# A graph attention stage: other places for the spreading, the one-hot matrices and the inverse root

## The diff under test

In the first hop the one-hot matrices `hot_t` are made by GpSimd ahead of its gathers instead of by VectorE; VectorE's three steps of the inverse root go behind the scores of the next round, its masks go to the end of the round, and ScalarE scales the rows first in a round instead of last. In the second hop TensorE's list puts `spread` between the two halves of the sums, `look_up` behind both `turn_chances`, and holds 12 fillers instead of 24.

```diff
--- before.py
+++ after.py
@@ -1835,6 +1835,8 @@
                     if octet.after(2):
                         sp.wait_ge(s["masked"], octet.number - 1)
                         sp.sem_inc(s["passed"], 1)
+                        sp.wait_ge(s["hot"], octet.number - 1)
+                        sp.sem_inc(s["passed"], 1)
                     sp.dma_start(row[:, octet.both, :], node_rows[bass.ds(octet.item, OCT), :].partition_broadcast(P))\
                         .then_inc(in_row[octet.half], 16)
 
@@ -1963,15 +1965,28 @@
                                        guarded[:, octet.half, 0:own_pe].unsqueeze(2).broadcast_to([P, own_pe, P]), ALU.mult)\
                         .then_inc(s["diag"], 1)
 
+                def find_nodes(octet):
+                    pool.wait_ge(in_row[octet.half], (octet.lap + 1) * 16)
+                    pool.sem_inc(s["passed"], 1)
+                    if octet.after(2):
+                        pool.wait_ge(s["looked"], octet.number - 1)
+                        pool.sem_inc(s["passed"], 1)
+                    pool.tensor_scalar(hot_t[:, octet.both, :], row[:, octet.both, :], c.item_id[:, 0:1], None, ALU.is_equal)\
+                        .then_inc(s["hot"], 1)
+
                 fixed = TILES // HOP
                 hops = load_hops(pool, graph)
                 for n in range(2 * fixed + 3):
+                    if not last_hop:
+                        find_nodes(Octet(0, n))
                     gather_fixed(Octet(0, n))
                     if own_pe and n > 0:
                         diagonals(Octet(0, n - 1))
                 pool.sem_inc(s["index_copied"], 2 * (2 * fixed + 3))
                 with pool.Fori(fixed, hops) as g:
                     for n in range(2):
+                        if not last_hop:
+                            find_nodes(Octet(g, n + 3))
                         gather(Octet(g, n + 3))
                         if own_pe:
                             diagonals(Octet(g, n + 2))
@@ -1991,8 +2006,9 @@
                     if o.after(2):
                         pass_wait(dve, s, s["looked"], o.number - 1)
                         pass_wait(dve, s, s["e_done"], o.number - 1)
-                    dve.tensor_scalar(hot_t[:, o.both, :], row[:, o.both, :], c.item_id[:, 0:1], None, ALU.is_equal)\
-                        .then_inc(s["hot"], 1)
+                    if last_hop:
+                        dve.tensor_scalar(hot_t[:, o.both, :], row[:, o.both, :], c.item_id[:, 0:1], None, ALU.is_equal)\
+                            .then_inc(s["hot"], 1)
                     dve.tensor_scalar(mask[:, o.both, :], row[:, o.both, :], c.item_id[:, 0:1], MASK, ALU.not_equal, ALU.mult)\
                         .then_inc(s["masked"], 1)
                     dve.tensor_tensor(kind[:, o.both, :],
@@ -2121,11 +2137,8 @@
                              (lambda o: inv2.weigh(dve, o), 0), (lambda o: inv2.improve(dve, o), 0), (square, 1),
                              (weigh, 1), (shift_bias, 0), (improve, 1)]
                 else:
-                    steps = [(find_nodes, 3), (find_slots, 1), (scores, 2)]
-                    steps += [(guard, 1), (part(add_self, 0), 1)] if not own_pe else []
-                    steps += [(part(add_up, 0), 1),
-                             (maximum, 2), (part(add_self, 1), 1), (part(add_up, 1), 1), (have_square, 1), (square, 1), (weigh, 1),
-                             (improve, 1)]
+                    steps = [(scores, 2), (square, 0), (weigh, 0), (improve, 0), (guard, 1), (part(add_self, 0), 1), (part(add_up, 0), 1),
+                             (maximum, 2), (part(add_self, 1), 1), (part(add_up, 1), 1), (find_nodes, 3), (find_slots, 2), (have_square, 1)]
                 run_octets(dve, graph, steps)
 
             @block.scalar
@@ -2176,9 +2189,9 @@
                              (part(chances, 0), 2), (part(chances, 1), 2), (lambda o: measure(o, 4, 4), 1), (decay, 2),
                              (lambda o: inv.guess(act, w.shift, o), 1), (part(take_chances, 0), 2), (part(take_chances, 1), 2), (apply, 0)]
                 else:
-                    steps = [(lambda o: measure(o, 0, 3), 1), (part(chances, 0), 2), (part(chances, 1), 2), (decay, 2),
-                             (part(take_chances, 0), 2), (lambda o: measure(o, 3, 5), 1), (part(take_chances, 1), 2),
-                             (lambda o: inv.guess(act, w.shift, o), 1), (part(scale_rows, 0), 1), (part(scale_rows, 1), 1)]
+                    steps = [(part(scale_rows, 0), 0), (part(scale_rows, 1), 0), (lambda o: measure(o, 0, 3), 1), (part(chances, 0), 2),
+                             (part(chances, 1), 2), (decay, 2), (part(take_chances, 0), 2), (lambda o: measure(o, 3, 5), 1),
+                             (part(take_chances, 1), 2), (lambda o: inv.guess(act, w.shift, o), 1)]
                 run_octets(act, graph, steps)
 
             @block.tensor
@@ -2275,11 +2288,10 @@
                     keep_busy(pe, c, ps_g[:, 0, 0:TILES + 1], n)
 
                 if last_hop:
-                    steps = [(find_slots, 3), (find_own, 1), (part(own_rows, 0), 1), (part(aggregate, 0), 1), (part(own_rows, 1), 1)]
-                    steps += [(part(own_rows, 2), 1), (part(aggregate, 1), 1), (part(aggregate, 2), 1), (part(own_rows, 3), 1)] if not own_dve else [
-                              (part(aggregate, 1), 1), (part(aggregate, 2), 1)]
-                    steps += [(spread, 2), (part(aggregate, 3), 1), (part(fill, 16), 2), (part(turn_chances, 0), 2), (look_up, 3),
-                             (part(fill, 4), 2), (part(turn_chances, 1), 2), (part(fill, 4), 2)]
+                    steps = [(find_slots, 3), (find_own, 1), (part(own_rows, 0), 1), (part(aggregate, 0), 1), (part(own_rows, 1), 1),
+                             (part(aggregate, 1), 1), (spread, 2), (part(own_rows, 2), 1), (part(aggregate, 2), 1), (part(own_rows, 3), 1),
+                             (part(aggregate, 3), 1), (part(fill, 6), 2), (part(turn_chances, 0), 2), (part(fill, 2), 2),
+                             (part(turn_chances, 1), 2), (look_up, 3), (part(fill, 4), 2)]
                 else:
                     steps = [(find_slots, 3)]
                     steps += [(find_own, 1), (part(own_rows, 0), 1), (part(own_rows, 1), 1)] if own_pe else []
```

## The program it belongs to

```
def agg(x):
    a_input = jnp.concatenate([x[head], x[tail]], axis=-1)
    e = jnp.sum((a_input @ fc_w.T + fc_b) * rel_e, axis=-1)
    e = jnp.where(e > 0, e, 0.2 * e)
    m = jax.ops.segment_max(e, head, num_segments=N)
    ex = jnp.exp(e - jax.lax.stop_gradient(m)[head])
    denom = jax.ops.segment_sum(ex, head, num_segments=N)
    w = ex / denom[head]
    agg_emb = jax.ops.segment_sum(x[tail] * w[:, None], head, num_segments=N)
    return agg_emb + x
x = entity_emb
for _ in range(n_hops):                       # n_hops = 2
    x = agg(x)
    norm = jnp.maximum(jnp.linalg.norm(x, axis=-1, keepdims=True), 1e-12)
    x = x / norm
```

## Baseline

| | before |
|---|---|
| time, median of 3 runs | 6923.41 us (6919.42 to 6923.83) |
| profiled execution | 6923.74 us |
| its span | 6922.0 us |
| mean granted TensorE clock | 0.929 |
| busy: TensorE matmul / VectorE / ScalarE / GpSimd | 89% / 75% / 61% / 57% |
| indirect gathers of both hops (L1926) | 408 + 408, busy 413.5 + 414.4 us |

### One profiled run, no edit

One profiled execution on the slowest core, in us unless ns is written; L12 is line 12 of the kernel. 1 busy time (PEld: TensorE's weight loads), 2 busy tenths in 40 slices (PEclk: granted clock), 3 DMA queues, 4 the chain that ended last, 5 costly groups with the idle time before them and its releaser, 6 DMA issues. The chain is left out here.

```text
span 6922.0 us, 161536 instructions
## 1 busy us (share of the span) xinstructions
PE 6169.9 (89%) x34976; PEld 4984.0 (72%) x35081; DVE 5204.7 (75%) x17621; ACT 4242.2 (61%) x14612; POOL 3974.4 (57%) x3682
## 2 busy tenths in 40 slices
PE   5676899998789998989999888888899998999999
PEld 2222788887788877779999766666677776888888
DVE  9888788988756654247777677777677776889998
ACT  0000799997214443248888666666688887777777
POOL 6677777776736666764444444444555555444443
PEclk9555999999889999999999899999899999999999
DMA  1200666776656666667777566666677776444443
GB/s 40 6 2 2 187 197 196 197 197 204 186 164 190 198 195 193 197 196 221 222 222 221 176 200 200 200 201 184 187 217 216 215 213 187 118 125 125 127 127 119
DMA packets 1165458, 1171.57 MB, mean 169 GB/s; under 512 B 308212, under 2 KB 1039756, under 8 KB 1164575
## 3 DMA queue, kind: packets, MB, share of 16 engines
q1 hardware_dynamic: 1007326, 953.22, 44.8%
q0 software_dynamic: 158016, 217.06, 13.2%
HBM read 961.54 MB, written 392.35 MB: 196 GB/s over the span
## 5 line engine op out<-in xcount | busy, mean ns | idle before, releaser
L208 POOL DMA_INDIRECT landing_first<-messages,by_dst_meta x768 | 824.9, 1074 | 695.8 <-PE l1b_ps_b L1481 366.7
L208 POOL DMA_INDIRECT landing_last<-x,by_dst_meta x384 | 439.2, 1144 | 556.2 <-PE l_ps_a L1618 483.1
L1926 POOL DMA_INDIRECT landing_last<-x,by_src_meta x408 | 413.5, 1014 | 469.8 <-PE l2a_ps_g L2225 275.8
L1926 POOL DMA_INDIRECT landing_last<-z,by_src_meta x408 | 414.4, 1016 | 450.8 <-PE l2b_ps_g L2225 320.4
L208 POOL DMA_INDIRECT landing_first<-in_x,by_src_meta x384 | 417.0, 1086 | 118.5 <-issue 113.5
L917 ACT ACT_TABLE_LOAD x1 | 1.3, 1283 | 702.2 <-PEq L117 702.2
L1479 PE MATMUL l1b_ps_b<-root,l1b_x_t 128*128 128x256 f32 x1600 | 425.0, 388 | 0.0
L941 PE MATMUL l_ps_b<-l_w,l_both 128*128 128x256 f32 x1624 | 421.7, 383 | 0.0
L944 PE MATMUL l_ps_b<-l_w,l_agg_t 128*128 128x256 f32 x1624 | 419.5, 381 | 0.0
L1479 PE MATMUL l1a_ps_b<-root,l1a_x_t 128*128 128x256 f32 x1584 | 415.6, 385 | 1.5 <-issue 0.7
L1435 ACT ACTIVATE l1a_x_t<-l1a_ps_x,by_dst_first 128x256 f32<-128x256 f32 x400 | 168.0, 471 | 398.0 <-PE l1a_ps_x L1467 398.0
(11 more groups left out here) (391 smaller groups left out, 20272.8 us busy)
## 6 DMA issues: line engine op xcount, KB each, us to landing
l_both<-in_x_both SPq DMA_DIRECT2D x416, 256.0 KB
l2a_x<-x SPq DMA_DIRECT2D x53, 1216.0 KB
z<-l2a_result SPq DMA_DIRECT2D x400, 152.0 KB, 2.9
x<-l1b_result SPq DMA_DIRECT2D x392, 152.0 KB, 3.0
l2b_x<-z SPq DMA_DIRECT2D x53, 1024.0 KB
l1b_x<-h SPq DMA_DIRECT2D x408, 128.0 KB, 2.1
l1b_res<-x SPq DMA_DIRECT2D x408, 128.0 KB
l2b_res<-x SPq DMA_DIRECT2D x51, 1024.0 KB
```

The source lines that it names most:

```text
L208: pool.indirect_dma_start(gathered[:, slot, 0:D], None, source[0:count, :], bass.IndirectOffsetOnAxis(ap=rows, axis=0), bounds_check=limit ...
L1926: pool.indirect_dma_start(gathered[:, k, :], None, x_in[0:N_NODES, :], bass.IndirectOffsetOnAxis(ap=rows, axis=0), bounds_check=limit, oob ...
```

## Timing with the edit

Run time went up by 0.58%.

| | before | after |
|---|---|---|
| time, median | 6918.78 us (10 runs, 6905.91 to 6926.84) | 6959.55 us (9 runs, 6944.40 to 6966.79) |
| ratio, 95% interval | | 1.0058 (1.0047 to 1.0069) |
| span of the profiled execution | 6922.0 us | 6967.3 us |
| mean granted TensorE clock | 0.929 | 0.912 |

The kernel became slower by 0.6%. VectorE takes one maximum per octet, 52 in each hop with those of the lead-in, so the first and the last of them bound 51 rounds. The view by tile gives for the maxima of before: duration min/median/max in ns, then the first and the last start in us.

The account below looks back on a forecast made before the run. Rings of waits between the engines were taken to set the time, 51 rounds in each hop. From 6923 us, -20 us in the first hop and -5 us in the second gave 6898 us, range 6835 to 6960 us.

Parts of the forecast that it names:

- The 12 fillers stood in slack and give nothing: Second hop, TensorE's list: the 12 fillers taken out were said to fill only idle time, so their removal changes nothing.
- The ring of the second hop: Second hop: eight gathers (10.5 us), diagonals (1.91 us), then TensorE's own rows to the next release (5.4 us), 18.4 us a round.
- The new order of TensorE's list: Second hop: own rows of about 1 us leave the stretch before release; round 17.6 to 19.9 us, taken 18.3, -5 us.
- The score that comes late, so that the spreading holds back the gathers: Second hop, way to slower: last four gathers and diagonals delayed 1.3 us a round, +66 us, 6970 us; slower 0.32.
- The first hop: First hop: root waits (1.36 us) and one-hot work (0.75 us) leave VectorE; gain 0.4 us a round, -20 us, at best -80.
- the wait for gathered rows: First hop: VectorE already waited in 13 of 23 rounds, 0.58 us each; a faster VectorE will stand there.
- the steps beside GpSimd's new instruction: First hop: GpSimd's new instruction can hold VectorE up; a 128x8 step took 1.75 us beside diagonals of 1.91 us.

## Review

### Why the prediction was wrong

The forecast was 6898 us, faster, and the kernel became slower, 6959.55 us. The main cause of that outcome is the clock of TensorE in the second hop: with twelve fillers in place of twenty-four the granted clock there fell from 0.95 to 0.83, and the first own rows and sums behind the wait for the diagonals, which lie on the ring that sets the round (gathers, diagonals, own rows and sums, release of the next gathers), took 1.83 and 1.91 us a group at a clock of 0.54. Putting twelve fillers back into the changed kernel, all of them into that wait, brought the clock to 0.99, the groups to 1.13 and 1.03 us and the kernel to 6853.64 us, 0.8% faster than before. Taking twelve fillers out of the kernel before, with nothing else changed, made it 1.2% slower, at a clock of 0.82 in the same stretch; there the slow clock cost mostly ahead of the own rows, which began 2.35 us behind the end of the diagonals in the mean in place of 0.96 us.

- **"The 12 fillers stood in slack and give nothing": the step that failed.** What they gave was the clock. With 12 of them and the old order of TensorE's list the second hop took 1054.1 us against 973.9 us. I counted the fillers as work and left out what the engine's rest does to what follows. The trace of before had a warning: the same first group of own rows took 1.61 us in one round (starting at 5243.35 us) and 1.13 us in the next (5262.10 us), at a mean clock of 0.95 over 400 us. The Trainium skill, page "TensorE: Matmul & The Clock Gate", section "Part 1: The HAM clock gate", says that TensorE's clock is gated by how busy it has recently been, with 1.2 GHz as the level at rest and 2.4 GHz when busy; the trace agrees: behind a wait of 3.53 us in the changed kernel four matmuls took 1.83 us at a granted clock of 0.54, further on in the round 1.03 us.
- **The ring of the second hop: right, its start off.** Eight gathers, the diagonals, the own rows and the release of the next gathers do close the round. I took 18.4 us from one good round, at a clock of 1.00; the mean was 19.10 us, since other rounds already ran at a slower clock (the next one took 19.37 us at 0.91).
- **The new order of TensorE's list (the spreading between the two halves of the sums), forecast at 18.3 us a round, or 17.6 with the score in time: shorter in one part, longer in another.** With 24 fillers in the new order the stretch from own rows to release was 4.54 us (forecast 5.4 less 1 = 4.4), but from the first gather to the diagonals it took 11.25 us (5403.81 to 5415.06) in place of 10.56 us, which the forecast had left as it was. The round of 18.30 us at a clock of 1.00 is as long as a round of the old order at that clock, 18.36 us. So it is not shown that the 26 us by which this hop was shorter than before (18.58 us a round in the mean) came from the order; the fuller clock, 0.99 against 0.95, may explain them, and the old order with more fillers was not run. With 12 fillers in both, the new order's hop took 1037.3 us and the old order's 1054.1 us, 17 us in favour of the new. I had forecast -5 us for the hop; it was +63.4 us.
- **The score that comes late, so that the spreading holds back the gathers, the named way to the slower side (6970 us): near the measured time by luck, as the score was not late.** In a round of the changed kernel the score was ready at 5412.72 us, and TensorE reached the spreading only at 5414.15 us. The second half of the gathers waited 0.7 us in place of 0.3 us, and as long in the fast kernel with 24 fillers in the new order.
- **The first hop: right in mechanism, somewhat low in size.** Forecast -20 us, measured -29.4 us in the changed kernel and -0.44% (0.27 to 0.61%) with the first hop's part of the change alone. 1.36 us of waits for the root and 0.75 us of one-hot work left VectorE's list, and with the latter 0.58 us of idle time ahead of it (13.3 us in 23 rounds) that I had not counted, 2.69 us a round in all; the round shortened by 0.58 us. Two things took nearly all of the rest, both named ahead: the wait for gathered rows grew from 0.33 us a round (7.5 us in 23) to 1.08 us (26.0 us in 24), and the steps beside GpSimd's new instruction cost VectorE 1.26 us a round. The Trainium skill, page "SBUF — State Buffer", section "Who interferes with whom", says that a VectorE instruction with two SBUF inputs contends with a GpSimd instruction that reads SBUF, and one with at most one does not, outside VectorE's 2-port modes. The trace agrees for two inputs: `z<-z,shrink` grew from 536 to 694 ns. For one it decides nothing: `z<-x,ps_g`, with one and a PSUM input, stayed at 527 ns, but none of these steps ran beside GpSimd's new instruction in that window, and the masks, also with one SBUF input, grew from 481 to 612 ns; in which mode they run is not shown. How the gain divides between the scaling first, the later root and GpSimd's matrices was not tried.

### What to carry to other kernels

A filler matmul in a wait may cost no time, but that does not make it useless: before taking one out, look at the granted clock of that stage and at what the first matmuls behind the wait would cost at half of it, above all when these matmuls lie on the ring. When work is moved, the wait moves with it, and so should the fillers: 24 fillers spread over the old order gave a clock of 0.95 in the second hop, 24 with sixteen of them in the new order's wait 0.99. The slow clock need not show in the matmuls right behind the longest wait: look at the clock between two releases of the ring, and at where each engine reaches it. And take the length of a ring from the mean over many rounds, not from one round.

### What the runs showed of the hardware that was not expected

- Twelve matmuls a round that nobody reads, about 2 us of 19 (sixteen took 2.82 us), were worth 80 us of the second hop in the old order (973.9 to 1054.1 us) and, put into the wait, 90 us in the new one (1037.3 to 947.8 us).
- GpSimd's comparison of 128x1024 f16 values with a value per partition, f32 out, took 2.87 us, more than its product of two f32 operands of 128x1024 with broadcasts (1.96 us); VectorE takes 0.75 us for the comparison.
- A VectorE step on two SBUF operands stood for nearly all of GpSimd's product: one `result` step of 128x256 took 2.10 us beside the diagonals of 1.97 us in the kernel with the new order and 32 fillers, where the steps behind it took 0.48 us.
